# Wq in two transfers, other orders on every engine, and thirteen transposes of the identity in a transformer layer on eight cores

**Trace summary.** The page is one execution under the profiler, slowest core; times in us unless marked ns, Lnnn a source line. Parts: engine busy times, 40 slices in busy tenths (PEclk is TensorE's granted clock), DMA queues, the critical chain, the costliest instruction groups (busy, mean ns, idle before and its releaser), DMA issues.

```text
span 292.7 us, 5215 instructions; the slowest of 8 cores (291.2 to 292.7 us)
## 1 busy us (share of the span) xinstructions
PE 279.0 (95%) x1772; PEld 232.1 (79%) x1772; DVE 158.3 (54%) x227; ACT 144.2 (49%) x223; POOL 129.0 (44%) x103
## 2 busy tenths in 40 slices
PE   0699999999999999999999999999999999999995
PEld 0599888888888878878888888888888888888884
DVE  3678579843508999686936344243243342432453
ACT  2565771454380387667855364364454354542400
POOL 2214361089300244964396823935755556353000
PEclk9999999999999999999999999999999999999999
DMA  6988000400003000000203004003003021020024
GB/s 166 310 263 268 12 2 2 141 5 0 2 0 111 1 2 2 1 2 1 72 2 141 2 2 143 1 0 146 0 10 134 2 83 61 2 73 0 0 110 180
DMA packets 6074, 17.99 MB, mean 61 GB/s; under 512 B 800, under 2 KB 1184, under 8 KB 5536
## 3 DMA queue, kind: packets, MB, share of 16 engines
q1 hardware_dynamic: 5904, 17.63, 18.1%
q10 hardware_dynamic: 144, 0.02, 0.0%
HBM read 15.55 MB, written 2.10 MB: 60 GB/s over the span
## 4 chain that ended last, share of the span: by engine, by line
PE 93%; DMA 3%; ACT 2%; issue 1%; DVE 0%; SPq 0%; ACTq 0%; DVEq 0%
PE lin L89 9%; PE lin L91 8%; PE lin L90 8%; PE ps_out L89 5%; PE ps_r L89 5%; PE ps_r L90 5%; PE ps_r L91 5%; PE ps_out L90 5%; PE ps_out L91 5%; PE ps_x L89 5%; PE ps_x L91 5%; PE ps_x L90 4%; DMA wq_lo_raw<-in_wqkvo 3%; PE ps_z L91 3%; PE ps_z L90 3%; PE ps_z L89 3%
## 5 line engine op out<-in xcount | busy, mean ns | idle before, releaser
L876 DVE TENSOR_TENSOR x<-ps_r,x 128x512 f32<-128x512 f32 x30 | 20.8, 692 | 55.1 <-PE ps_r L91 55.1
L584 ACT ACTIVATE snaps<-ps_x 128x512 f32<-128x512 f32 x21 | 12.6, 600 | 37.9 <-PE ps_x L91 37.9
L866 DVE TENSOR_TENSOR h_lo<-h_lo_raw,h_hi 128x512 fp32r<-128x512 f32 x32 | 24.2, 763 | 11.0 <-ACT h_hi L606 11.0
L406 POOL TENSOR_TENSOR w_lo<-w_lo_raw,w_hi 128x1024 fp32r<-128x1024 f32 x7 | 17.0, 2425 | 28.7 <-ACT w_hi L555 28.7
L599 ACT ACTIVATE h_lo_raw<-h_lo_raw,cols 128x512 f32<-128x512 f32 x21 | 15.2, 724 | 21.6 <-DVE h_lo_raw L861 21.6
L89 PE MATMUL ps_out<-w_hi,h_lo 128*128 128x512 f32 x64 | 25.0, 390 | 0.3 <-DVE h_lo L866 0.3
L91 PE MATMUL ps_out<-w_hi,h_hi 128*128 128x512 f32 x64 | 24.9, 389 | 0.0
L90 PE MATMUL ps_out<-w_lo,h_hi 128*128 128x512 f32 x64 | 24.9, 389 | 0.0
L333 POOL TENSOR_TENSOR rstd<-var_eps,minus_half 128x1 f32<-128x1 f32 (+2 forms) x12 | 8.4, 700 | 36.3 <-DVE var_eps L835 30.5
L89 PE MATMUL ps_r<-w_hi,h_lo 128*128 128x512 f32 x60 | 23.5, 391 | 0.0
L91 PE MATMUL ps_r<-w_hi,h_hi 128*128 128x512 f32 x60 | 23.4, 389 | 0.0
(11 more groups left out here) (185 smaller groups left out, 759.6 us busy)
## 6 DMA issues: line engine op xcount, KB each, us to landing
w_lo_raw<-in_w SPq DMA_DIRECT2D x16, 512.0 KB, 4.6
x<-in_x SPq DMA_DIRECT2D x8, 256.0 KB, 10.3
out<-x SPq DMA_DIRECT2D x7, 256.0 KB, 2.1
wq_lo_raw<-in_wqkvo SPq DMA_DIRECT2D x1, 1024.0 KB, 8.9
wk_lo_raw<-in_wqkvo SPq DMA_DIRECT2D x1, 1024.0 KB, 12.0
wv_lo_raw<-in_wqkvo SPq DMA_DIRECT2D x1, 1024.0 KB, 14.7
wo_lo_raw<-in_wqkvo SPq DMA_DIRECT2D x1, 1024.0 KB, 20.2
bv_all<-in_rows SPq DMA_DIRECT2D x1, 256.0 KB, 16.2
```

What stands on the lines that cost most here:

```text
L406: pool.tensor_tensor(w1_lo[n % 2][:, 4:8], w1_raw[n % 2][:, 4:8], w1_hi[n % 2][:, 4:8].bitcast(F32), ALU.subtract).then_inc(w1s_split, 1)
L584: act.activation(snaps[:, j], ps_x[:, :], ACT.Copy).then_inc(snap_done[j], 1)
L866: dve.tensor_tensor(lo, raw, hi.bitcast(F32), ALU.subtract).then_inc(h_split[c], 1)
L876: dve.tensor_tensor(x[:, tile], acc_bank(n, tile), x[:, tile], ALU.add).then_inc(acc_added, 1)
```

**Starting point.**

- time, median of 3 runs (lowest to highest): 293.81 us (293.58 to 294.38)
- the profiled execution: its time, its span on the slowest core: 294.32 us, 292.7 us
- spans of the eight cores: 291.2 to 292.7 us
- busy, TensorE (PE): 279.0 us, 95% of the span
- busy, VectorE (DVE), ScalarE (ACT), GpSimd (POOL): 158.3, 144.2, 129.0 us
- share of the chain that ended last: PE 93%, DMA 3%, ACT 2%, issue 1%
- longest waits of PE: 7.2 us for the first normalised tile, 2.4 us for wq_hi, 0.4 us for bT, 0.3 us for h_lo
- granted TensorE clock, in every slice of the page: 9 of 9

**Reference program.**

```python
# x: (128, 64, 512) float32, adj: (128, 64, 64) bool; HEADS = 8, HEAD_DIM = 64, D_FF = 2048
nx = _layernorm(x, ln1_g, ln1_b)
q = (nx @ Wq + bq).reshape(B, S, HEADS, HEAD_DIM)
k = (nx @ Wk + bk).reshape(B, S, HEADS, HEAD_DIM)
v = (nx @ Wv + bv).reshape(B, S, HEADS, HEAD_DIM)
scores = jnp.einsum('bqhd,bkhd->bhqk', q, k) / np.sqrt(HEAD_DIM)
scores = jnp.where(adj_mask[:, None, :, :], scores, NEG)
attn = jax.nn.softmax(scores, axis=-1)
out = jnp.einsum('bhqk,bkhd->bqhd', attn, v).reshape(B, S, H)
out = out @ Wo + bo
x = x + out
nx = _layernorm(x, ln2_g, ln2_b)
mlp = jax.nn.gelu(nx @ W1 + b1, approximate=False) @ W2 + b2
return x + mlp
```

**Patch.** The load of Wq is cut into two transfers of 512 KB, chunks 0 and 1 before tiles 2 and 3 of x, chunks 2 and 3 behind them, each with its own semaphore. ScalarE makes wq_hi of a chunk as soon as its half is there, and takes the two chunks of the first half before nx_hi of chunks 2 and 3. VectorE makes wq_lo of chunk 0 before nx_lo of chunk 0. TensorE runs twelve transposes of the identity ahead of the first token transposes and one more behind them; they write a bank that nobody reads before it is written anew. In the lists of all engines neighbouring steps change places; no step is added or dropped there.

```diff
@@ PE_ORDER (eight pairs of neighbours change places; three of them) @@
-    ("U", 0, 7), ("U", 0, 10), ("U", 0, 2), ("S", 0, 0), ("U", 0, 5), ("U", 0, 8), ("S", 0, 1), ("U", 0, 11),
-    ("P", 0, 0), ("U", 1, 0), ("U", 1, 3), ("O", 0, 0), ("U", 1, 1), ("U", 1, 4), ("P", 0, 1), ("W", 0, 0),
+    ("U", 0, 7), ("U", 0, 10), ("U", 0, 2), ("S", 0, 0), ("U", 0, 5), ("U", 0, 8), ("U", 0, 11), ("S", 0, 1),
+    ("P", 0, 0), ("U", 1, 0), ("U", 1, 3), ("O", 0, 0), ("U", 1, 1), ("P", 0, 1), ("U", 1, 4), ("W", 0, 0),
...
@@ semaphores @@
-        w_loaded = [sem(f"w{c}_loaded") for c in "qkvo"]
+        wq_loaded, w_loaded = [sem(f"wq{c}_loaded") for c in range(2)], [None] + [sem(f"w{c}_loaded") for c in "kvo"]
@@ the queue of loads @@
             for half in range(2):
                 for t in range(2 * half, 2 * half + 2):
                     sp.dma_start(x[:, t, :], x_tiles[t]).then_inc(x_loaded[t], 16)
-                if half == 0:
-                    sp.dma_start(w_raw[0][:, :, :], wqkvo[0]).then_inc(w_loaded[0], 16)
+                chunks = slice(2 * half, 2 * half + 2)
+                sp.dma_start(w_raw[0][:, chunks], wqkvo[0][:, chunks]).then_inc(wq_loaded[half], 16)
             sp.dma_start(w_raw[1][:, :, :], wqkvo[1]).then_inc(w_loaded[1], 16)
@@ ScalarE @@
             def wq_hi_of(c):
-                act.wait_ge(w_loaded[0], 16)
+                act.wait_ge(wq_loaded[c // 2], 16)
                 act.activation(w_hi[0][:, c, :], w_raw[0][:, c], ACT.Copy).then_inc(w_hi_done[0], 1)
...
             first_hi(0, 0)
             wq_hi_of(0)
             first_hi(0, 1)
+            wq_hi_of(1)
             first_hi(0, 2)
-            wq_hi_of(1)
-            wq_hi_of(2)
             first_hi(0, 3)
             first_raw(0, 2)
             first_raw(0, 3)
+            wq_hi_of(2)
             wq_hi_of(3)
...
             affine(1, nxT_raw, nx_done)
             affine(2, nxT_hi, nx_hi_done)
-            take_k(0, 0)
-            take_k(0, 1)
-            take_k(0, 2)
             affine(2, nxT_raw, nx_done)
-            take_k(0, 3)
...
@@ VectorE @@
             nx_raw(0, 0)
+            wq_lo_of(0)
             first_lo(0, 0)
-            wq_lo_of(0)
             ln_stats(2)
             ln_stats(3)
...
             dve.wait_ge(bv_loaded, 16)
+            take_v(0, 0)
             mask_and_shift(0, 0)
-            take_v(0, 0)
             take_v(0, 1)
...
@@ TensorE @@
             pe.wait_ge(ident_done, 1)
+            for _ in range(3 * TILES):
+                pe.transpose(lin[KC - 1][:, 0:P], ident[:, :], ident[:, :])
             token_transposes(0, range(2))
+            pe.transpose(lin[KC - 1][:, 0:P], ident[:, :], ident[:, :])
             first_queries(0, range(FIRST_CHUNKS))
             token_transposes(0, range(2, TILES))
             first_queries(0, range(FIRST_CHUNKS, KC))
```

More of the change, by code:

```diff
@@ L424, in _ @@
             rstd_of(0, TILES, NT, TILES)
+            fill_neg(0)
             weight_lo(3, slice(0, KC))
-            fill_neg(0)
             bias_x(0)
+            bias_x(1)
             fill_neg(1)
             fill_neg(2)
-            bias_x(1)
             bias_x(2)
+            w2_lo_of(0)
             bias_x(3)
-            w2_lo_of(0)
             bias_x(4)
@@ L436, in _ @@
             bias_x(6)
+            rstd_of(1, 0, 1, 1)
             bias_x(7)
-            rstd_of(1, 0, 1, 1)
             rstd_of(1, 1, 2, 2)
             w1_lo_a(0)
+            w2_lo_of(1)
+            w1_sums(1)
             rstd_of(1, 2, 3, 3)
+            fill_neg(3)
             rstd_of(1, 3, 4, 4)
-            fill_neg(3)
-            w1_sums(1)
             rstd_of(1, 4, 5, 5)
-            w2_lo_of(1)
+            w1_lo_a(1)
             w1_lo_s(1)
-            w1_lo_a(1)
+            bias_x1(4)
             rstd_of(1, 5, 6, 6)
-            bias_x1(4)
-            t1_sum(4)
+            t3_sum(4)
             bias_x1(5)
             rstd_of(1, 6, 7, 7)
-            t3_sum(4)
+            t1_sum(4)
             rstd_of(1, 7, 8, 8)
             t3_sum(5)
+            t3_sum(6)
             t1_sum(5)
-            t3_sum(6)
             t1_sum(6)
@@ L463, in _ @@
             operand_lo(3)
+            bias_x1(6)
             w1_sums(2)
-            bias_x1(6)
             w1_lo_a(2)
@@ L634, in _ @@
             affine(0, nxT_raw, nx_done)
+            take_k(0, 0)
+            take_k(0, 1)
             affine(1, nxT_hi, nx_hi_done)
@@ L637, in _ @@
             affine(2, nxT_hi, nx_hi_done)
-            take_k(0, 0)
-            take_k(0, 1)
-            take_k(0, 2)
             affine(2, nxT_raw, nx_done)
-            take_k(0, 3)
             affine(3, nxT_hi, nx_hi_done)
             affine(3, nxT_raw, nx_done)
+            take_k(0, 2)
+            take_k(0, 3)
             exponent(0, 0)
             take_probT(0, 0)
+            w2_hi_of(0)
+            exponent(0, 1)
             take_q(1, 0)
-            exponent(0, 1)
-            w2_hi_of(0)
             take_q(1, 1)
@@ L652, in _ @@
             att_hi(0, 0)
+            take_probT(0, 1)
+            w2_hi_of(1)
             take_k(1, 1)
-            take_probT(0, 1)
             att_hi(0, 1)
-            take_q(1, 2)
             w1_hi_a(0)
             take_k(1, 2)
+            take_q(1, 2)
             ln2_affine(0)
-            w2_hi_of(1)
             ln2_affine(1)
+            ln2_hi(0)
+            take_q(1, 3)
             take_k(1, 3)
-            take_q(1, 3)
-            ln2_hi(0)
             ln2_hi(1)
             exponent(1, 0)
+            w1_hi_a(1)
             take_probT(1, 0)
             ln2_affine(2)
-            w1_hi_a(1)
             att_hi(1, 0)
@@ L679, in _ @@
             gelu(0, "C11")
+            ln2_hi(4)
             h_hi_of(0, "C11")
             ln2_affine(5)
-            ln2_hi(4)
             gelu(0, "C21")
@@ L685, in _ @@
             ln2_affine(6)
+            snap(1, 0)
             ln2_affine(7)
@@ L688, in _ @@
             ln2_hi(6)
-            snap(1, 0)
+            ln2_hi(7)
             t_hi_of(0)
-            ln2_hi(7)
             t_hi_of(1)
+            gelu(1, "C11")
             t_hi_of(2)
-            gelu(1, "C11")
+            gelu(0, "C12")
             h_hi_of(1, "C11")
-            act.activation(spare[:, :], minus_half[:, 0:1], ACT.Gelu)
-            gelu(0, "C12")
             h_hi_of(0, "C12")
@@ L700, in _ @@
             h_hi_of(0, "C22")
+            act.activation(spare[:, :], minus_half[:, 0:1], ACT.Gelu)
             t_hi_of(3)
@@ L705, in _ @@
             gelu(1, "C22")
+            h_hi_of(1, "C22")
             gelu(1, "C21")
-            h_hi_of(1, "C22")
             gelu(1, "C12")
@@ L954, in _ @@
             dve.wait_ge(bv_loaded, 16)
+            take_v(0, 0)
             mask_and_shift(0, 0)
-            take_v(0, 0)
             take_v(0, 1)
+            normalise(0, 0)
+            mask_and_shift(0, 1)
             take_v(0, 2)
-            normalise(0, 0)
             take_v(0, 3)
-            mask_and_shift(0, 1)
             normalise(0, 1)
@@ L966, in _ @@
             residual(0, 1)
+            ln2_norm(0)
             ln2_var(1)
-            ln2_norm(0)
             att_lo(0, 1)
@@ L975, in _ @@
             mask_and_shift(1, 0)
+            residual(0, 3)
             ln2_norm(2)
-            residual(0, 3)
             normalise(1, 0)
@@ L995, in _ @@
             ln2_var(5)
+            ln2_norm(5)
             residual(1, 2)
-            ln2_norm(5)
             ln2_var(6)
+            h_lo_of(0, "C11")
             residual(1, 3)
@@ L1001, in _ @@
             ln2_norm(6)
-            h_lo_of(0, "C11")
+            ln2_lo(4)
             ln2_norm(7)
             h_lo_of(0, "C21")
-            ln2_lo(4)
             ln2_lo(5)
+            add(1, "C11")
             ln2_lo(6)
-            add(1, "C11")
             ln2_lo(7)
@@ L1017, in _ @@
             add_acc(0, 0)
+            add_acc(0, 1)
             add(1, "C22")
-            add_acc(0, 1)
             add_acc(0, 2)
```

**Estimate beforehand.** TensorE was taken to bound the kernel; 1.6 us from the start, 0.3 from the fast pace and 0.1 from the orders sum to 2.0 us, from 293.8 to 291.8 us, with 290.7 to 293.1 us to hold 8 times in 10.

**Outcome.** Change in run time: -0.24%.

The changed kernel takes 293.20 us (median of 20 runs) where the kernel before takes 293.88 us (20 runs): a ratio of 0.9976, 95% interval 0.9969 to 0.9983, so 0.7 us faster (0.5 to 0.9 us). The forecast was 2.0 us.

The account below looks back on a forecast made before the run.

Parts of the forecast that it names:

- TensorE bounds the kernel and a gain at the start reaches the end: Whole kernel: from 27 us on TensorE hardly waits, so what is won at the start should reach the end.
- 1.6 us from Wq: Start: half of Wq lands near 8.5 us, wq_hi ends near 10.0 instead of 11.55 us, first product about 1.6 us earlier.
- 0.2 to 0.4 us from the fast pace: Start: identity transposes may bring TensorE's fast pace forward, which secures the 1.6 us and adds 0.2 to 0.4 us.
- a wait for tiles 2 and 3 takes part of an early rise: Start: two chunks shrink from 5.1 to 2.9 us, but most becomes a wait for normalised tiles, near 15.0 to 15.6 us.
- These tiles' transposes, put at 17.15 us: Kernel before: transposes of tiles 2 and 3 started at 17.15 us, taken as 14.59 plus three times 0.85.
- 0.1 us from the orders: Other orders: could win waits for bT, 0.4 us, and h_lo, 0.3 us, or open new ones; counted 0.1 us.
- The swaps open new waits: Attention or MLP: three or four waits of 0.6 us each eat the start's gain, leaving 294.2 us; slower 0.04.

**Why the prediction was wrong: half of Wq lands hardly earlier than the whole.**

**Main cause.** The kernel became 0.7 us faster (ratio 0.9976) and not 2.0 us, because the first of the two Wq transfers, 512 KB, lands at 9.98 us on average of the cores and the first product starts 0.6 us earlier instead of 1.6 us. What was gained came from the new orders more than from the start: by the stages of the traces 0.6 us from the orders and 0.3 us from the start, with 0.3 us lost at the end. The prediction counted the landing at 8.5 us, an estimate for which it gave no working. Half the bytes didn't take half the time: between 6 and 8 us, while this transfer was on the way, one core moved 0.54 MB in 66 packets with Wq whole and 0.30 MB in 74 packets with Wq cut, at a busy share of 0.92 and 0.89, and so it was on every core (0.41 to 0.63 MB in the three kernels with Wq whole, 0.23 to 0.36 MB in the five with Wq cut). The cut runs across each partition's row, so each packet is 4 KB instead of 8 KB, and by these rows it takes 385 ns instead of 446 ns. With the second half, Wk and all loads behind them held back the first half still landed at 10.04 us, so those weren't what made it late.

Why a packet of the first half takes so long stays open. Its length alone isn't the reason: the second half has packets of 4 KB as well, and they took 159 ns each (440 GB/s) between 10.8 and 11.2 us on one core of the changed kernel, but 394 ns (152 GB/s) between 12 and 13 us on one core of the run with the loads held, where they travelled alone after a pause. A half stored without gaps in memory, or cut into rows of 8 KB, wasn't tried.

The Trainium skill, page "DMA: Bandwidth & Descriptors", section "Measured (HBM→SBUF, 128 partitions, SWDGE, issued from GpSimd)", advises batches of 1 MiB or more for three quarters of the peak rate. These loads are issued from the SyncE queue. The first transfers go the way that the page says, 270 GB/s with 1,024 KB and 152 GB/s with 512 KB; the second half of Wq, 512 KB too, moved at 440 GB/s, so by this trace the size of the transfer alone doesn't set the rate.

Point by point:

- **TensorE bounds the kernel and a gain at the start reaches the end.** Right. From the first product into ps_out (the first output product of the MLP, near 130 us) to the end of TensorE's work it is 158.3 us on average in every kernel, to 0.02 us.
- **1.6 us from Wq, because its first half would land at 8.5 us: the failed step.** It landed at 9.98 us. The first product came 0.63 us earlier in the pair of profiled executions (11.45 and 10.82 us), and part of that is scatter: an execution with the whole Wq had its first product at 10.92 us. Over three kernels with one transfer and five with two it is 11.21 against 10.90 us, 0.3 us. With the start of the change alone the kernel took 293.62 us, ratio 0.9989, 0.3 us less.
- **0.2 to 0.4 us from the fast pace.** Not shown. The thirteen transposes of the identity were to bring the fast pace forward. Without them the time was the same (293.22 us, ratio 0.9976 both). From the first product to the first Wk product it was 14.91 us without them and 14.64 us with them, but 14.50 us in the kernel with the new orders alone, which lacks them too: the difference lies within the scatter. On two cores of the changed kernel the fast pace did follow them, but was lost again before the first product: on core 2, behind 3.1 us without work, the first pair of token transposes at 7.86 us took 0.41 us, but the pair at 8.92 us took 0.66 us, and the granted clock is shown as 0.50 from 9 to 10 us and as 1.00 again from 15 to 16 us. That a wait for tiles 2 and 3 takes part of an early rise was forecast rightly (0.2 to 0.5 us on three cores). These tiles' transposes, put at 17.15 us in the kernel before, start at 16.95 us in its timeline, a misreading of 0.2 us.
- **0.1 us from the orders: mis-sized too, the other way.** With the new orders alone TensorE needed 103.41 us instead of 104.05 us from the first Wk product to ps_out, on average of eight cores: 0.6 us, of which 0.4 us is the wait for bT, the transposed input of the MLP, that is gone on every core. The wait of 0.3 us for h_lo stayed. That the kernel as a whole is faster by this alone isn't shown by its time (293.53 us, ratio 0.9992, interval 0.9979 to 1.0006).
- **The swaps open new waits.** The prediction's way to a loss, waits in attention or the MLP that swapped steps open, happened on a small scale. GpSimd's sums of a W1 block moved ahead of an rstd. Where that block is late, on one core of eight in the profiled execution, TensorE waits 1.5 us near 99 us and that core becomes the slowest (292.1 us). With the sums back behind the rstd no such wait was left and the time was 293.01 us (ratio 0.9966, 0.9954 to 0.9978), which suggests 0.2 us but doesn't prove it against 293.20 us. With the weight loads held back three cores of eight had the wait, 1.3 to 1.6 us, and the kernel took 294.99 us.
- **Not foreseen: the tail.** From TensorE's last work to the end of the span it is 3.45 us in the kernel before and 3.41 us with the orders alone; with Wq in one transfer and all else changed 3.53 us; in the five kernels with two transfers 3.65 to 3.90 us. So kernels with two transfers end about 0.3 us later there. What the tail does in that time the rows don't say; this stays open.

The sum that the stages give is 0.3 us at the start, 0.6 us from the first Wk product to ps_out and 0.3 us lost in the tail, 0.6 us in all, against 0.7 us measured; these are means of cores with a scatter as large as the terms, so the agreement is no proof of each. The start was to give nearly all and gave less than half; the range (down to 0.7 us gained) was missed by 0.1 us.

**What to carry to other kernels.**

Cutting a transfer in half brings its first half earlier only if the engines then pass bytes at the same rate: look at packets and GB/s in the stretch where it travels. Before a cause is put down to the packets' length, look for packets of the same length elsewhere in the trace: here they took 159 ns in one stretch and 385 ns in another. When a step of an in-order engine that waits for a load is moved ahead of a small step that others need, a late load on one core of eight is enough to set the time, so look at every core's waits. Landing times scatter by 0.8 to 1.6 us from core to core and by 0.5 us in the mean of eight from one execution to the next: a forecast of a start read from one core needs that much room.

**What the runs showed of the hardware.**

- While the first Wq transfer travelled (6 to 8 us), packets of 4 KB took 385 ns and packets of 8 KB 446 ns of an engine, at 152 and 270 GB/s. Packets of 4 KB of the second half took 159 ns at 440 GB/s (10.8 to 11.2 us, core 2 of the changed kernel).
- VectorE's norm of 128x512 float32 took 1.28 us while GpSimd's memset of 0.96 us ran, and 0.54 us in another execution on the same core without it. In the kernel before, a norm that started 0.2 us behind a GpSimd sum of 2.46 us took 2.54 us, on each of the eight cores (near 114 us). The Trainium skill, page "SBUF — State Buffer", section "🔬 SBUF: two separate sides", says that the port pair which the two engines share is an exclusive lock and the loser blocks for the whole instruction. The extra 2.0 us of the 2.25 us that the sum still had to run agrees with that roughly, and so does the extra 0.74 us beside the memset.
- TensorE's matmuls of 256 columns took 213 ns, the 1.2 GHz level, in stretches whose granted clock is shown as 1.00, in the kernel before and on six cores of the changed one; on cores 2 and 4 of the changed kernel the same pace stands beside a granted clock of 0.50. At the start the durations tell the level, not that column. TensorE had worked on 24 of them without a gap, from 10.88 to 16.13 us, on core 5 without the identity transposes, and sped up in the token transposes behind them. The time of the rise differs by core: between 12.9 and 16.4 us the first faster row starts, in one execution of the changed kernel.
